# A two-layer transformer forward pass on eight cores: LoRA products, abs sums, third-norm work and the first loads of the last stage moved

**Trace summary.** The page is one execution under the profiler, slowest core; times in us unless marked ns, Lnnn a source line. Parts: engine busy times, 40 slices in busy tenths (PEclk is TensorE's granted clock), DMA queues, the critical chain, the costliest instruction groups (busy, mean ns, idle before and its releaser), DMA issues.

```text
span 1990.1 us, 28956 instructions; the slowest of 8 cores (1955.0 to 1990.1 us)
## 1 busy us (share of the span) xinstructions
PE 1499.8 (75%) x8772; PEld 824.4 (41%) x8772; DVE 1073.0 (54%) x1665; ACT 962.0 (48%) x1539; POOL 768.9 (39%) x705
## 2 busy tenths in 40 slices
PE   0565356778888969897968578565677899999995
PEld 0354342334434435444534244232443455555552
DVE  0322217667777856655755656532767646564712
ACT  0201214578668747446844454433336465656541
POOL 1142443012232220036665728464634442616174
PEclk9976665888989979898989788787888999999997
DMA  9699895356767689485541422537240000201022
GB/s 254 100 169 179 181 198 155 95 131 195 234 194 235 190 195 245 82 168 145 146 114 34 129 73 69 131 121 167 88 103 18 18 0 1 60 26 59 11 56 79
DMA packets 120393, 241.17 MB, mean 121 GB/s; under 512 B 11728, under 2 KB 59424, under 8 KB 116016
## 3 DMA queue, kind: packets, MB, share of 16 engines
q1 hardware_dynamic: 96112, 168.02, 29.0%
q0 software_dynamic: 17552, 62.30, 17.7%
q10 hardware_dynamic: 6576, 9.00, 1.8%
HBM read 246.82 MB, written 37.87 MB: 143 GB/s over the span
## 4 chain that ended last, share of the span: by engine, by line
PE 35%; DMA 17%; issue 12%; ACT 11%; DVE 11%; POOL 9%; another core or an unknown queue 3%; SPq 1%; DVEq 1%; POOLq 0%; ACTq 0%
PE p4pm L1881 11%; DMA sbf<-sTe_i 5%; PE psm L920 5%; PE psm L898 4%; PE p4pm L1869 4%; PE psm L1582 3%; DMA wq<-w 3%; DMA wst<-w2T_i 2%; DVE p4acc L1974 2%; ACT p4acc L2089 2%; POOL X L1546 2%; ACT p4c L2098 2%; POOL X L1432 2%; DMA xr<-xpre_i 2%
## 5 line engine op out<-in xcount | busy, mean ns | idle before, releaser
L1869 PE MATMUL p4pm<-p4xq,p4w1q 128*128 128x416 bf16 (+1 forms) x1280 | 247.7, 349 | 53.9 <-DVE p4acc L1974 44.4
L688 POOL TENSOR_TENSOR tst<-tst,sbf 128x512 f32<-128x512 f32 x96 | 124.1, 1312 | 407.8 <-ACT tst L679 407.8
L1974 DVE SCALAR_TENSOR_TENSOR p4acc<-p4pm,cwm,p4acc 128x412 f32<-128x412 f32 (+1 forms) x320 | 186.6, 637 | 85.0 <-ACT p4acc L2089 84.7
L1881 PE MATMUL p4pm<-p4ch,p4w2q 128*128 128x412 f16 (+1 forms) x1280 | 226.8, 336 | 0.0
L1869 PEld LDWEIGHTS p4pm<-p4xq,p4w1q 128*128 128x128 fp8e4 x1280 | 124.1, 100 | 173.1 <-issue 91.8
L898 PE MATMUL psm<-xa,w2b 128*128 128x412 bf16 x960 | 185.9, 353 | 4.8 <-DVE Y L1000 4.1
L920 PE MATMUL psm<-VB,w2b 128*128 128x412 bf16 x960 | 183.0, 348 | 7.3 <-ACT VB L1115 3.8
L2204 POOL TENSOR_TENSOR p4tmp<-p4c,p4s 128x824 f32<-128x824 bf16 (+1 forms) x80 | 140.4, 1782 | 83.4 <-ACT p4s L2105 75.4
L1881 PEld LDWEIGHTS p4pm<-p4ch,p4w2q 128*128 128x128 fp8e4 x1280 | 123.9, 97 | 97.3
L1510 POOL TENSOR_SCALAR wring<-wring,wscale 128x512 f32<-128x512 f32 x128 | 102.6, 802 | 142.7 <-DMA wring<-w2T_i 75.9
L1518 ACT ACTIVATE w<-wring 128x512 fp8e4<-128x512 f32 x128 | 80.0, 628 | 157.3 <-POOL wring L1512 93.4
(11 more groups left out here) (207 smaller groups left out, 2777.2 us busy)
## 6 DMA issues: line engine op xcount, KB each, us to landing
qb<-qTw_i SPq DMA_DIRECT2D x96, 256.0 KB, 5.3
sbf<-sTe_i SPq DMA_DIRECT2D x96, 256.0 KB, 6.7
xbin<-xpre_i POOLq DMA_DIRECT2D x16, 1024.0 KB, 23.4
wst<-w1T_i SPq DMA_DIRECT2D x32, 512.0 KB, 7.9
wst<-w2T_i SPq DMA_DIRECT2D x32, 512.0 KB, 7.7
wring<-w1T_i SPq DMA_DIRECT2D x64, 256.0 KB, 3.6
wring<-w2T_i SPq DMA_DIRECT2D x64, 256.0 KB, 3.3
xr<-xpre_i POOLq DMA_DIRECT2D x12, 1024.0 KB, 24.5
```

Of the source, the lines that this page charges most:

```text
L688: e.tensor_tensor(t, t, sbf[half_slot(j)][:], ALU.mult).then_inc(S["dqs"], 1)
L1869: mm = e.matmul(ps4[g % 4][:, 0:ow(t) + 4], w1q[:, ch * DH + hc * 128:ch * DH + (hc + 1) * 128], xq[t % 2][:, ch * TW:ch * TW + ow(t) + 4] ...
L1881: mm = e.matmul(ps4[g % 4][:, 0:ow(t)], w2q[:, hc * 1024 + oc * 128:hc * 1024 + (oc + 1) * 128], cqh[t % 2][:, hc * OW:hc * OW + ow(t)], s ...
L1974: e.scalar_tensor_tensor(a, ps4[g % 4][:, 2 * k:2 * k + ow(t)], cwm[:, hc * 3 + k:hc * 3 + k + 1], a, ALU.mult, ALU.add).then_inc(S[f"p4t{ ...
```

**Old kernel.**

- time, median of 3 runs: 1997.81 us (1994.77 to 2032.77)
- the profiled execution: 1992.16 us, span 1990.1 us on its slowest core
- spans of the eight cores: 1955.0 to 1990.1 us
- TensorE products busy: 1499.8 us (75%)
- VectorE / ScalarE / GpSimd busy: 1073.0 / 962.0 / 768.9 us
- 850 to 1350 us (stage 3), TensorE clock granted: 0.74 to 1.00 by stretches of 50 us

**Task.**

```
x = LN(x + attention(x))          # causal, no softmax, one 64-wide head repeated 16 times, projection
h = x                             # LN below is over the 1024 channels
for blk in range(3):              # weights: 4-bit codes * group scale, plus a rank-32 LoRA product
    y = h @ W[2*blk].T + bias;  y = gelu(LN(y) * g + b)
    h = y @ W[2*blk+1].T + bias + h
x = LN(x + h)
xn = x / rms(x)                   # third sublayer, width 2048
u = silu(xn @ Wu.T + bu);  v = silu(xn @ Wv.T + bv)
o = u * toeplitz_over_two_positions(v)      # zero and pos coefficients
x = LN(x + (o @ Wo.T + bo + x))
xq = round(x * 127 / max|x|) * max|x| / 127           # per token
w  = clip(round(w / mean|w|), -1, 1) * mean|w|        # ternary w1 (4096x1024), w2 (1024x4096)
h  = silu(depthwise_conv3(xq @ w1.T) + cb)
out = LN(x + act_quant(h) @ w2.T)
```

**Patch.** In stage 2 the LoRA products and one of the adds stand two chunks later in each half-step; the abs sums, three in each half-step before, are now two in half-steps with dequantisation units and five in those without, from four buffers and not three. In stage 3 the slots of the weight pieces, of the third norm's products, squares and multiplications, of the abs maximum's transposes, of the token scale and of the quantising multiplications are moved; the rounding to integers keeps fp32 and is written in place. The convolution's weights and the first tile of stage 4 are loaded earlier, which moves tiles in SBUF (`p4acc`, `p4xq0`, `cw4`, `cb4`). `tensor_B` and `vector_B` change as `tensor_A` and `vector_A` do.

```diff
-NWS = 3
+NWS = 4
...
             for h in range(2, 2 * NK):
-                for u in units_of(h)[:1]:
-                    prep_next(e, u)
-                for oc in (1, 3):
+                for oc in range(DCH):
+                    if oc == 2:
+                        for u in units_of(h)[:1]:
+                            prep_next(e, u)
+                    if oc == 6:
+                        for u in units_of(h)[1:]:
+                            prep_next(e, u)
                     wsum_next(e, h, oc)
-                for u in units_of(h)[1:]:
-                    prep_next(e, u)
-                wsum_next(e, h, 6)
...
-        WSUM0 = 4
+        def wsum_table():
+
+            out = {}
+            for h in range(4, 2 * NK):
+                for oc in ((2, 6) if units_of(h) else (1, 2, 4, 5, 7)):
+                    if len(out) < 64:
+                        out[h, oc] = len(out)
+            assert len(out) == 64
+            return out
+
+        WSUM = wsum_table()
 
         def wsum_of(h, oc):
-
-            i = 3 * (h - WSUM0) + {1: 0, 3: 1, 6: 2}.get(oc, 1000)
-            return i if h >= WSUM0 and 0 <= i < 64 else None
+            return WSUM.get((h, oc))
...
         def tensor_A(e, k, units, late=()):
...
-                if oc == 1 and late:
+                if oc == 3 and late:
                     prep_lora(e, late[0])
-                if oc == 5 and units:
+                if oc == 7 and units:
                     prep_lora(e, units[0])
...
         def vector_A(e, k, units, late=()):
...
-                if oc == 3 and late:
+                if oc == 5 and late:
                     prep_add(e, late[0])
                 vector_wsum(e, 2 * (k - 1), oc)
...
         def scalar_ln_second(e, t):
             ev = LNE["2", t]
             d = ln_rs(ev)
+            if t == 0:
+                e.wait_ge(S["p4ab"], 64)
...
         def gpsimd_x_integer(e, t, ch):
-            e.tensor_scalar(Xq(ch, t), Xc(ch, t * ST, (t + 1) * ST), MAGIC, MAGIC, ALU.add,
-                            ALU.subtract).then_inc(S["x3mg"], 1)
+            xs = Xc(ch, t * ST, (t + 1) * ST)
+            e.tensor_scalar(xs, xs, MAGIC, MAGIC, ALU.add, ALU.subtract).then_inc(S["x3mg"], 1)
...
         def vector_x_round(e, t, ch):
-            e.tensor_tensor(Xq(ch, t), Xq(ch, t), r1b[:], ALU.mult).then_inc(S["x3ts"], 1)
+            e.tensor_tensor(Xq(ch, t), Xc(ch, t * ST, (t + 1) * ST), r1b[:], ALU.mult).then_inc(S["x3ts"], 1)
...
         def slots():
                     if j < 32:
-                        n = int((j >= 11 and j % 3 < 2, j % 4 < 3)[t]) if t < 2 else int(
-                            j in (7, 8, 9, 10, 18, 26, 27, 28, 29, 30, 31))
+                        n = int((j >= 9, j >= 4 and j % 3 < 2)[t] if t < 2 else 9 <= j < 23)
                     else:
-                        n = 2 if j >= 34 else 0
+                        n = (2 if 34 <= j < 39 else 0) if t < 2 else 2 if 34 <= j < 38 else 0
...
         def p3_sync(e):
+            e.wait_ge(S["dqp"], 6 * DCH)
+            e.dma_start(cw[:], io["cw"].rearrange("p c t -> p (c t)")).then_inc(S["p4cw"], 16)
+            e.dma_start(cb4[:], io["cb"]).then_inc(S["p4cw"], 16)
...
+                    if t == NT - 1 and j == 33:
+                        p4_load(e, 0)
...
         def p3_gpsimd(e):
             for t in range(NT):
                 for j in range(40):
-                    if t and j == 36:
+                    if t >= 2 and j == 0:
+                        gpsimd_n3(e, t - 2)
+                        gpsimd_x_spill(e, t - 2)
+                    if t == NT - 1 and j == 38:
                         gpsimd_n3(e, t - 1)
                         gpsimd_x_spill(e, t - 1)
-                    if t >= 2 and j == 19:
+                    if t >= 2 and j == 23:
                         gpsimd_x_mult(e, t - 2)
                     for i in PIECE[t, j]:
...
         def p3_tensor(e):
-                    if t and j == 1:
+                    if t and j == 2:
                         tensor_ln_mean(e, LNE["3", t - 1])
-                    if t and j == 9:
+                    if t and j == 10:
                         tensor_ln_var(e, LNE["3", t - 1])
...
-                    if t >= 2 and j == 14:
+                    if t >= 2 and j == 18:
                         tensor_x_max(e, t - 2, LNE["3", t - 1])
-                    if t >= 2 and j in (16, 18):
-                        tensor_x_rows(e, t - 2, (j - 16) // 2)
-            tensor_ln_mean(e, LNE["3", NT - 1])
+                    if t >= 2 and j in (21, 23):
+                        tensor_x_rows(e, t - 2, (j - 21) // 2)
 
         def tensor_tail(e, i):
-            if i == 1:
+            if i == 0:
+                tensor_ln_mean(e, LNE["3", NT - 1])
+            if i == 3:
                 tensor_ln_var(e, LNE["3", NT - 1])
-            if i in (4, 10):
-                tensor_x_max(e, 3 + (i - 4) // 6, LNE["3", NT - 1])
-            if i in (5, 11):
-                tensor_x_rows(e, 3 + (i - 5) // 6, 0)
-            if i in (6, 13):
-                tensor_x_rows(e, 3 + (i - 6) // 7, 1)
+            if i in (8, 14):
+                tensor_x_max(e, 3 + (i - 8) // 6, LNE["3", NT - 1])
+            if i in (9, 15):
+                tensor_x_rows(e, 3 + (i - 9) // 6, 0)
+            if i in (10, 17):
+                tensor_x_rows(e, 3 + (i - 10) // 7, 1)
...
         def p3_scalar(e):
-                        if j == 2:
+                        if j == 3:
                             scalar_ln_msq(e, ev)
-                        for ch in {2: (0,), 3: (1, 2), 4: (3,), 5: (4, 5), 6: (6, 7)}.get(j, ()):
+                        for ch in {3: (0,), 4: (1, 2), 5: (3,), 6: (4, 5), 7: (6, 7)}.get(j, ()):
...
-                    if t >= 2 and j in (17, 19):
-                        scalar_x_rows(e, t - 2, (j - 17) // 2)
+                    if t >= 2 and j in (22, 24):
+                        scalar_x_rows(e, t - 2, (j - 22) // 2)
...
+            scalar_ln_cast(e, LNE["3", NT - 1], 7)
+
+        def scalar_tail(e, i):
             ev = LNE["3", NT - 1]
-            scalar_ln_cast(e, ev, 7)
-            scalar_ln_msq(e, ev)
-            for ch in range(DCH):
-                scalar_ln_square(e, ev, ch)
-
-        def scalar_tail(e, i):
-            if i == 2:
+            if i == 0:
+                scalar_ln_msq(e, ev)
+            if i < 2:
+                for ch in range(4 * i, 4 * i + 4):
+                    scalar_ln_square(e, ev, ch)
+            if i == 4:
                 scalar_ln_third(e, NT - 1, 0)
                 scalar_ln_third(e, NT - 1, 1)
-            if i in (5, 7):
-                scalar_x_rows(e, 3, (i - 5) // 2)
-            if i in (12, 14):
-                scalar_x_rows(e, 4, (i - 12) // 2)
+            if i in (9, 11):
+                scalar_x_rows(e, 3, (i - 9) // 2)
+            if i in (16, 18):
+                scalar_x_rows(e, 4, (i - 16) // 2)
...
         def p3_vector(e):
-                    if t == 2 and j == 21:
+                    if t == 2 and j == 26:
                         vector_x_ends(e, 0)
-                    if t >= 2 and j == 12:
+                    if t >= 2 and j == 13:
                         vector_x_max(e, t - 2)
-                    if t >= 2 and j == 15:
+                    if t >= 2 and j == 18:
                         vector_x_scale(e, t - 2)
...
         def vector_tail(e, i):
-            if i == 0:
-                vector_x_max(e, 3)
-            if i == 2:
+            if i == 4:
                 vector_ln_var(e, LNE["3", NT - 1])
-            if 2 <= i < 6:
-                vector_ln_sub(e, LNE["3", NT - 1], 2 * (i - 2))
-                vector_ln_sub(e, LNE["3", NT - 1], 2 * (i - 2) + 1)
-            if i in (4, 10):
-                vector_x_scale(e, 3 + (i - 4) // 6)
-            if i == 8:
-                vector_x_max(e, 4)
-            if i == 17:
+            if 1 <= i < 5:
+                vector_ln_sub(e, LNE["3", NT - 1], 2 * (i - 1))
+                vector_ln_sub(e, LNE["3", NT - 1], 2 * (i - 1) + 1)
+            if i in (6, 11):
+                vector_x_max(e, 3 + (i - 6) // 5)
+            if i in (8, 14):
+                vector_x_scale(e, 3 + (i - 8) // 6)
+            if i == 21:
                 vector_x_ends(e, 4)
-            for t, a in ((3, 11), (4, 18)):
+            for t, a in ((3, 15), (4, 23)):
...
         def p4_sync(e):
-            e.wait_ge(S["p3gd"], 32 * NT)
-            e.dma_start(cw[:], io["cw"].rearrange("p c t -> p (c t)")).then_inc(S["p3b"], 16)
-            e.dma_start(cb4[:], io["cb"]).then_inc(S["p3b"], 16)
-            p4_load(e, 0)
...
         def p4_load(e, t):
-                e.wait_ge(S["p3mm"], 40 * NT)
+                e.wait_ge(S["p3mm"], 40 * NT if t else 40 * NT - 8)
```

More of the change, by code:

```diff
@@ L282, in build_fused @@
             sb(s4, "p4pad0", [128, 360], F32)
-            xq = [sb(s4, f"p4xq{i}", [128, DCH * TW], BF16) for i in range(2)]
-            cw = sb(s4, "cw4", [128, 96], F32)
```

(21 more changed lines are left out.)

**Effect.** The edit saved 6.0% of the run time.

The changed kernel takes 1879.81 us (median of 6 runs, the lowest 1873.85) against 1996.34 us of the kernel before in the same comparison; the ratio is 0.9395, with a 95% interval of 0.9362 to 0.9428. Runs in which one die was disturbed are left out of the ratio, though they are in the medians. The profiled execution took 1875.64 us, with spans of 1841.4 to 1874.1 us over the cores.

What follows compares the result with a forecast made beforehand. The prediction took TensorE to set the pace in stages 2 to 4, standing still at step ends in stage 3. Gains of 106 us and costs of 21 us gave 1998 - 106 + 21 = 1913 us, range 1865 to 1962 us.

Steps and rivals of the forecast that it cites:

- Step-end waits: Stage 3, ends of steps: mean products wait 79.1 us for the third norm's casts; about 60 us expected back.
- Slow products behind the waits: Stage 3, after step-end waits: eight products take 2.91 us where later ones take 1.40; 5 times 1.5 us, 7 us back.
- Gate waits of the output products: Stage 3, before the output products: 25.3 us from pieces held behind the quantising multiplications, which now run first; 15 us back.
- Transposes of the abs maximum: Stage 3: they wait 21.1 us and get three more groups of 1.4 us in each of three steps; 12 us back.
- Step 0: Stage 3: nine more pieces within its 32 gate slots, waiting 2.1 us each for stores; 19 us lost.
- Stage 2: LoRA products two groups later save 12 of 30.1 us waiting for w2b; five sum tiles in half-steps without units cost 2 us.
- The strongest way to end slower: Transfers, not GpSimd, set the pieces' pace; nothing comes back, costs 19 and 25 us: 2042 us; slower by over 2%: 0.03.

**Why the prediction was right.**

The prediction was 1913 us, in a range of 1865 to 1962 us, with 0.85 for faster by over 2%; 1880 us was measured, a ratio of 0.9395. The main cause of the gain is the order of GpSimd's list in stage 3: the third norm's multiplications, 10.8 us at a stretch (the 9.60 us of the prediction are seven of the eight), stood between weight pieces whose casts ScalarE makes ahead of its norm casts, which TensorE's mean products wait for. With these multiplications alone put back into the changed kernel it took 1940 us, and the waits at the ends of steps 1 to 3 went from 3.9 to 18.8 us, as the mean of eight cores; with them alone moved in the kernel before, the waits fell from 17.8 to 7.6 us, and the stage was 38.7 us shorter. The second cause is the move of the weight pieces and of the quantisation, 37.4 us alone; both together 92.7 of the stage's 117.0 us. Of the other 24.3 us most is the first load of stage 4, for which TensorE waited 9.3 us with these two moves alone, and a group of mean products (2.9 us, behind a wait of 5.7 us) that now stands in stage 4. The stages before and after hardly changed (3.6 and 1.7 us longer).

A list that is worked strictly in order is what makes this possible. The Trainium skill says so of ScalarE, VectorE and GpSimd ("PSUM — Partial Sum Buffer", section "Engine vs sequencer instructions": their queues are strict FIFO); by that rule, the traces agree, since in the kernel before the pieces of slot 36 ran behind the 10.8 us of multiplications.

Point by point, measured on core 6 unless a mean is named:

- Step-end waits, 60 of 79.1 us expected back. 15.2 us are left in stage 3, in four waits, and 5.0 us in one behind the first group of stage 4: 58.9 us came back. Right in size, and right in its main mechanism, the multiplications. The other reason given, fewer pieces at a step's end, did nothing alone: with the pieces moved and the multiplications left, the waits at the ends of steps 1 to 3 rose from 17.8 to 19.9 us, and with both moved they were 5.5 us where the multiplications alone had brought 7.6 us.
- Slow products behind the waits, 7 us expected (five times eight products). This step failed: four of these five groups of eight still took 2.90 us in the changed kernel and one took 1.56 us, so some 1.4 us came back there. Yet the products of stage 3 took 397.7 us before and 379.4 us after, 18.4 us less, of which 2.9 us are eight products that now stand in stage 4. The other 15.5 us had no term, and most of them go with the gate waits of the next point: as means of eight cores the products took 400.1 us in the kernel before, 397.2 us with the multiplications moved alone, and 385.4 us with the pieces and the quantisation moved alone. The mean clock of the stage rose from 0.87 to 0.96. Before, eight products took 2.90 us after a wait and 1.56 us in a full stretch (1.40 us from one group's start to the next), which are the two levels, 1.2 and 2.4 GHz. The Trainium skill describes the same two levels ("TensorE: Matmul & The Clock Gate", section "What's actually happening"); by that rule, the trace agrees.
- Gate waits of the output products, 15 of 25.3 us expected. They fell to 2.6 us: 22.7 us. With the pieces and the quantisation moved alone they fell to 2.5 us, so they were theirs, as predicted, and almost wholly. The trace bears out the mechanism, pieces held behind the quantising multiplications: in step 2 of the kernel before GpSimd was at these for 22 us, and ScalarE, with the gates' activations behind a piece, waited 9.28 us for it.
- Transposes of the abs maximum, 12 us expected over three steps. They fell from 15.2 to 5.1 us: 10.1 us.
- Step 0, a cost of 19 us expected for nine more pieces at 2.1 us of waiting for stores. From the start of the stage to the next step's mean products it took 96.4 us and not 89.3 us, of which 1.4 us is the product group by which these were put back: 5.7 us. The store waits hardly came: ScalarE's rose from 16.6 us in 8 to 21.5 us in 13, by 4.9 us and not by 19 us. Of the 8.2 us that the kernel before waited at the end of this step 0.95 us was left, and TensorE paid in one place: 10.5 us for the second norm's casts. This term was mis-sized twice: nine more pieces did not bring nine more waits of 2.1 us, and ScalarE's waits were counted as if they were TensorE's.
- The first load of stage 4 was in no term. TensorE's wait of 7.0 us for it (8.3 us as the mean of eight cores) is gone; with the load alone put back into the changed kernel it took 1889 us, 10 us more of mean span.
- Stage 2, 12 us of gain less 2 us of cost expected: this step failed. The waits of the LoRA products for w2b did fall, from 30.1 to 11.5 us, but stage 2 became 3.6 us longer as the mean of eight cores. With stage 2 as before in the changed kernel it took 505.6 us and not 509.6 us, and the time, 1871 us, was not worse. The wait went over to the variance products of the norm and to the free banks: 23.8 us less in one place, 24.2 us more in the other. The prediction took a wait that a later place in TensorE's list shortens for time that the stage gets back. Here TensorE waited elsewhere instead; that VectorE, on which both waits hang, was late either way is likely and was not shown.

In sum, stage 3 gave 117.0 us where 94 - 19 = 75 us were expected, and stage 2 gave nothing where 10 us were. The misses went in opposite directions, so that the total was nearer than the steps: that is luck, while the largest term, the 60 us of the step ends, was right for its reason. The strongest way to end slower, that transfers and not GpSimd set the pieces' pace at the step ends, is refuted: with the same twelve pieces and only the multiplications moved, the waits fell from 17.8 to 7.6 us. The stores do hold ScalarE there too (four waits, 7.5 us in all, at the end of step 1 of the kernel before, beside 8.67 us for GpSimd), so they can be part of what was left.

**What to carry to other kernels.**

A wait's releaser is only the first link: TensorE waited for ScalarE, ScalarE for GpSimd, and GpSimd did work that nobody needed for another step. Look in each engine's list for long work that stands ahead of short work with a reader, and move it to where nothing urgent follows; that nobody reads it for a whole step is what makes room for the move.

Two moves can be worth more together (92.7 us) than one by one (38.7 and 37.4 us): the pieces moved alone lengthened the waits at four step ends by 12.9 us, and with the multiplications moved as well that loss was gone. Part of the surplus can also come from the last set of multiplications, which stood in slot 38 with both and in slot 36 alone. A shorter wait is a gain only if the stage is shorter: compare the stage's length between its first products on all cores, not the wait's row.

**What the runs showed of the hardware.**

Short waits in a row were paid twice here. The kernel before had 15 gate waits of 1.3 to 4.7 us in stage 3 besides the long ones. In one row of five of them, 1.26 to 1.69 us each with single products between, the granted clock was 0.64 over 10 us, four of the five products took 0.50 us and not 0.33 us, and the sixteen behind them took 4.79 us, where the same sixteen take 2.96 us in the changed kernel, without the waits. With the pieces and the quantisation moved alone, which took the gate waits from 25.3 to 2.5 us and left the long ones, the stage's products took 14.7 us less (400.1 and 385.4 us, means of eight cores), though the shorter waits of the transposes are in that too.

How long the long waits were hardly mattered for the products: with the multiplications put back, the waits at the step ends were 18.8 us and not 3.9 us, and the stage's products took 380.4 us and not 380.0 us. The mean granted clock was 0.92 and not 0.96 all the same, so a stage's mean clock does not say how fast its products ran.

One wait's length does not say what the eight products behind it take, either. They took 2.90 us after a wait of 4.5 us as after one of 17.8 us, and 1.75 us after one of 3.79 us; after two waits of 2.5 us, in two kernels, they took 1.56 us and 2.91 us.
